# Cross-attention value products at four column positions of the array

**Trace summary.** One profiled execution on the slowest core, in us unless ns is written; L12 is line 12 of the kernel. 1 busy time (PEld: TensorE's weight loads), 2 busy tenths in 40 slices (PEclk: granted clock), 3 DMA queues, 4 the chain that ended last, 5 costly groups with the idle time before them and its releaser, 6 DMA issues.

```text
span 1150.4 us, 22445 instructions
## 1 busy us (share of the span) xinstructions
PE 1095.1 (95%) x7000; PEld 961.0 (84%) x7000; DVE 854.2 (74%) x2561; ACT 695.5 (60%) x1302; POOL 752.7 (65%) x811
## 2 busy tenths in 40 slices
PE   4899999999999999999999899999799999999996
PEld 3699999998999999999998778887578787877784
DVE  3788788877787888878777777776376777677764
ACT  3566666666666666666665565554456566656653
POOL 5778778877787788778777334442166566656664
PEclk8999999999999999999999899999899999999998
DMA  8400010010001001000000111121133333333431
GB/s 238 115 1 1 1 29 2 1 29 3 1 2 29 2 1 29 2 1 2 1 2 1 29 39 45 30 53 29 39 111 113 122 121 120 113 121 112 126 113 56
DMA packets 44170, 57.05 MB, mean 50 GB/s; under 512 B 6872, under 2 KB 20640, under 8 KB 44064
## 3 DMA queue, kind: packets, MB, share of 16 engines
q1 hardware_dynamic: 44064, 55.74, 16.3%
HBM read 46.80 MB, written 2.62 MB: 43 GB/s over the span
## 4 chain that ended last, share of the span: by engine, by line
PE 87%; DVE 4%; ACT 3%; POOL 2%; issue 2%; DMA 1%; SPq 0%; POOLq 0%; DVEq 0%; ACTq 0%
PE bank L1728 15%; PE bank L1559 15%; PE bank L1561 14%; PE bank L1560 14%; PE bank L1554 5%; PE bank L1715 4%; PE bank L1784 4%; PE bank L1701 3%; PE bank L1749 2%; PE bank L1693 2%; PE bank L1774 1%; PE bank L1770 1%; PE bank L1630 1%; POOL gated L873 1%; PE bank L1598 1%
## 5 line engine op out<-in xcount | busy, mean ns | idle before, releaser
L873 POOL TENSOR_TENSOR gated<-silu,spread 128x512 f32<-128x512 f32 x128 | 165.0, 1292 | 121.1 <-ACT silu L1132 104.3
L730 POOL TENSOR_TENSOR y_lo<-y,y_hi 128x512 fp32r<-128x512 f32 x96 | 122.7, 1278 | 117.8 <-ACT y_hi L925 117.8
L1728 PE MATMUL bank<-w,hid 128*128 128x128 f32 x1536 | 186.8, 275 | 1.2 <-DVE hid L1190 0.6
L1728 PEld LDWEIGHTS bank<-w,hid 128*128 128x128 f32 x1536 | 178.9, 192 | 2.4 <-DVE hid L1190 1.2
L932 ACT ACTIVATE leaky<-bank 128x512 f32<-128x512 f32 x192 | 114.9, 599 | 97.1 <-PE bank L1561 90.2
L1526 DVE TENSOR_TENSOR eh_lo<-bank,eh_hi 128x512 fp32r<-128x512 f32 x136 | 93.5, 688 | 66.6 <-ACT eh_hi L1122 66.1
L1190 DVE TENSOR_TENSOR hid<-bank,leaky 128x512 f32<-128x512 f32 x192 | 130.1, 680 | 4.8 <-ACT leaky L932 4.0
L1122 ACT ACTIVATE eh_hi<-bank 128x512 fp32r<-128x512 f32 x136 | 81.3, 598 | 71.2 <-DVE bank L1515 69.1
L923 ACT ACTIVATE y<-bank,ln_cols 128x512 f32<-128x512 f32 x96 | 75.2, 783 | 77.5 <-PE bank L1554 76.1
L1559 PE MATMUL bank<-y_hi,w_hi 128*128 128x512 f32 x240 | 104.5, 435 | 7.8 <-POOL y_lo L730 4.4
L1132 ACT ACTIVATE silu<-bank 128x512 f32<-128x512 f32 x136 | 81.1, 596 | 41.5 <-PE bank L1561 39.7
(11 more groups left out here) (254 smaller groups left out, 3111.0 us busy)
## 6 DMA issues: line engine op xcount, KB each, us to landing
spread<-comb_rows SPq DMA_DIRECT2D x256, 128.0 KB, 2.9
q_stack<-qp_hi SPq DMA_DIRECT2D x64, 64.0 KB, 2.0
q_stack<-qp_lo SPq DMA_DIRECT2D x32, 64.0 KB, 2.0
out_x<-final SPq DMA_DIRECT2D x8, 256.0 KB, 2.7
w_in<-in_L_attn_w SPq DMA_DIRECT2D x6, 256.0 KB, 2.7
w<-in_L_attn_w SPq DMA_DIRECT2D x6, 256.0 KB, 3.5
X<-in_x SPq DMA_DIRECT2D x2, 256.0 KB, 3.5
ctx_rows<-in_ctx SPq DMA_DIRECT2D x1, 512.0 KB, 11.2
```

Source lines behind the costliest of these rows:

```text
L730: pool.tensor_tensor(lo[:], y[:], hi[:].bitcast(F32), ALU.subtract).then_inc(s_lo, 1)
L873: pool.tensor_tensor(gated[:, at, :], silu[:, at, :], spread[:, p % SPREADS, :], ALU.mult).then_inc(mx["gated"], 1)
L1728: ins = pe.matmul(res_ps[:, t, :], hid[:, c, t * P:(t + 1) * P], w_2[par(n3)][:, c, :], start=(c == 0), stop=(c == FC - 1))
```

**Starting point.**

- median of 3 runs: 1152.49 us (1151.27 to 1153.47)
- profiled execution: 1152.17 us, span 1150.4 us
- PE busy: 1095.1 us (95% of the span)
- PE weight loads busy: 961.0 us (84%)
- DVE busy: 854.2 us (74%)
- ACT busy: 695.5 us (60%)
- POOL busy: 752.7 us (65%)
- chain that ended last: PE 87%, DVE 4%, ACT 3%, POOL 2%, issue 2%
- value products (L1784), 8 groups: 65.8 us of PE, in 256 records

**Computes.**

```python
qp = jnp.einsum('bld,ed->ble', q, Wq)
scores = jnp.einsum('bld,bmd->blm', qp, kv)          # 64 context rows per batch
idx = jnp.argmax(scores, axis=-1)
mem = jnp.take_along_axis(kv, idx[..., None], axis=1)
mkv = jnp.einsum('bld,ed->ble', mem, Wkv)
mk, mv = jnp.split(mkv, 2, axis=-1)                  # 8 wide each, shared by 16 heads
qh = qp.reshape(b, l, h, dh).transpose(0, 2, 1, 3)
logits = jnp.einsum('bhld,bmd->bhlm', qh, mk) * scale
attn = jax.nn.softmax(logits, axis=-1)
out = jnp.einsum('bhlm,bmd->bhld', attn, mv)
out = out.transpose(0, 2, 1, 3).reshape(b, l, d)
return jnp.einsum('bld,ed->ble', out, Wc)
```

**Change tried.** The value products of a pair take 32 stationary columns (16 of values, 16 of counts) in place of 128, and four pairs write to the four 32-row parts of one PSUM bank, a "side"; each side has four pairs and is done in one piece. The first side stands behind all logits of its group, ahead of the memory products; the second one in the next turn, behind the first product for the head maxima. Values and counts are then turned together, so that tokens lie on the partitions; DVE inverts the sums and multiplies there, and the quotients are turned back and copied for the projection. The zeroed columns of the stationary matrices are gone. Buffers keep their addresses, with spacers in the place of what was dropped.

```diff
 VW = 2 * XD
-HALF = DIM // 2
-VPAD = HALF - VW
-VALUES, COUNTS, VALUES_AGAIN = VPAD, VPAD + HALF, VPAD + 2 * HALF
-VCOLS = VALUES_AGAIN + HALF
+VCOLS = 2 * VW
+SIDE = XPAIRS // 2
...
-        low_half, high_half = slice(0, HALF), slice(HALF, DIM)
-        pair_sums = ((bank[:, 6, :], low_half, high_half), (bank[:, 7, :], high_half, low_half))
+        side_ps = (bank[:, 6, :], bank[:, 7, :])
...
-            def cross_weights_out(n, upper):
-
-                sums, rows, weights = pair_sums[upper]
-                act.wait_ge(cx["pv"], n.done(XPAIRS, (1 + upper) * (XPAIRS // 2)))
-                if upper == 0 and (n - 1).real:
-                    act.wait_ge(cx["proj"], (n - 1).done())
-                act.activation(xo_raw[rows, :], sums[rows, :], ACT.Copy)
-                act.activation(xo_t[rows, :], sums[weights, :], ACT.Copy).then_inc(cx["den"], 1)
-
-            def cross_widen(n):
-
-                act.wait_ge(cx["rden"], n.done())
-                act.activation(den_wide[:].rearrange("p t (h d) -> p t h d", d=XD),
-                               den_rec[:].unsqueeze(3).to_broadcast([P, GT, XH, XD]), ACT.Copy).then_inc(cx["dwide"], 1)
+            def cross_sums_out(n, side):
+
+                act.wait_ge(cx["pv"], n.done(2, side + 1))
+                act.activation(sums_s[side][:], side_ps[side], ACT.Copy).then_inc(cx["sums"], 1)
+
+            def cross_xo_out(n):
+
+                act.wait_ge(cx["xot"], n.done())
+                act.activation(xo_t[:], side_ps[1], ACT.Copy).then_inc(cx["xoc"], 1)
...
             def cross_act(i):
                 if (i - 2).real:
-                    cross_weights_out(i - 2, 1)
+                    cross_sums_out(i - 2, 1)
...
-                if (i - 2).real and not is_group(i - 2, last_group):
-                    cross_widen(i - 2)
...
+                if (i - 2).real and not is_group(i - 2, last_group):
+                    cross_xo_out(i - 2)
                 if i.real:
                     cross_blocks(i)
                 if n.real:
-                    cross_weights_out(n, 0)
+                    cross_sums_out(n, 0)
...
-                for at in (VALUES, VALUES_AGAIN):
-                    dve.tensor_tensor(hi[:, :, at:at + VW].rearrange("p b (m d) -> p b m d", m=2), seen, counts, ALU.mult)
+                dve.tensor_tensor(hi[:, :, 0:VW].rearrange("p b (m d) -> p b m d", m=2), seen, counts, ALU.mult)
...
-            def inverse(n):
-
-                dve.wait_ge(cx["dent"], n.done())
-                turned = den_ps().rearrange("p (t h d) -> p t h d", t=GT, d=XD)
-                dve.reciprocal(den_rec[:], turned[:, :, :, 0]).then_inc(cx["rden"], 1)
+            def cross_divide(n, side):
+
+                dve.wait_ge(cx["st"], n.done(2, side + 1))
+                values, sums = side_parts(side)
+                dve.reciprocal(den_rec[:, side].rearrange("p (k m) -> p k m", m=2),
+                               sums.rearrange("p k (m d) -> p k m d", m=2)[:, :, :, 0]).then_inc(cx["rden"], 1)
+                dve.wait_ge(cx["rden"], n.done(2, side + 1))
+                for t in range(GT):
+                    heads = slice(t * SIDE * 2, (t + 1) * SIDE * 2)
+                    ins = dve.tensor_tensor(xo_tok[:, t, side, :].rearrange("p (q m d) -> p q m d", q=SIDE, m=2),
+                                            values[:, t * SIDE:(t + 1) * SIDE, :].rearrange("p q (m d) -> p q m d", m=2),
+                                            den_rec[:, side, heads].rearrange("p (q m) -> p q m", m=2).unsqueeze(3).to_broadcast([P, SIDE, 2, XD]),
+                                            ALU.mult)
+                ins.then_inc(cx["xo"], 1)
...
                 if n2.real:
-                    inverse(n2)
+                    cross_divide(n2, 0)
...
                 if n2.real:
-                    dve.wait_ge(cx["rect"], n2.done())
-                    dve.tensor_tensor(xo_t[:], den_ps(), xo_raw[:], ALU.mult).then_inc(cx["xo"], 1)
+                    cross_divide(n2, 1)
...
-            def weighted(n, p):
-
-                pe.wait_ge(cx["exp"], n.done(XPAIRS, p + 1))
-                upper, q = divmod(p, XPAIRS // 2)
-                sums, at = pair_sums[upper][0], (COUNTS if upper else VALUES) - VW * q
+            def weighted(n, side):
+
+                pe.wait_ge(cx["exp"], n.done(XPAIRS, SIDE * (side + 1)))
+                if side == 0:
+                    pe.wait_ge(cx["vals"], n.done())
+                    if (n - 1).real:
+                        pe.wait_ge(cx["xo"], (n - 1).done(2, 1))
                 for b in range(GB):
                     cols = slice(b * SEQ, (b + 1) * SEQ)
-                    ins = pe.matmul(sums[:, cols], vals[n.slot(2)][:, b, at:at + DIM], prob_t[p % PROBS][:, cols],
-                                    start=(q == 0 and b == 0), stop=(q == XPAIRS // 2 - 1), skip_group_check=True)
+                    for q in range(SIDE):
+                        ins = pe.matmul(side_ps[side][VCOLS * q:VCOLS * (q + 1), cols], vals[n.slot(2)][:, b, :],
+                                        prob_t[SIDE * side + q][:, cols], start=True, stop=True, skip_group_check=True)
                 ins.then_inc(cx["pv"], 1)
 
-            def turn_sums(n):
-
-                summed = fixed(pe, n.done(2))
+            def turn_sums(n, side):
+
+                copied = fixed(pe, n.done(2, side + 1))
                 pe.wait_ge(ident_ok, 1)
-                pe.wait_ge(cx["den"], summed)
+                pe.wait_ge(cx["sums"], copied)
                 for t in range(GT):
-                    ins = pe.transpose(den_ps()[:, t * P:(t + 1) * P], xo_t[:, t * P:(t + 1) * P], ident[:])
-                ins.then_inc(cx["dent"], 1)
-
-            def turn_inverses(n):
-
-                widened = fixed(pe, n.done())
+                    ins = pe.transpose(side_ps[side][:, t * P:(t + 1) * P], sums_s[side][:, t * P:(t + 1) * P], ident[:])
+                ins.then_inc(cx["st"], 1)
+
+            def turn_xo(n):
+
+                divided = fixed(pe, n.done(2))
                 pe.wait_ge(ident_ok, 1)
-                pe.wait_ge(cx["dwide"], widened)
+                pe.wait_ge(cx["xo"], divided)
                 for t in range(GT):
-                    ins = pe.transpose(den_ps()[:, t * P:(t + 1) * P], den_wide[:, t, :], ident[:])
-                ins.then_inc(cx["rect"], 1)
+                    ins = pe.transpose(side_ps[1][:, t * P:(t + 1) * P], xo_tok[:, t].rearrange("p s n -> p (s n)"), ident[:])
+                ins.then_inc(cx["xot"], 1)
...
             def cross_pe(i):
...
                     log_max(n1, 0)
                 if n2.real:
-                    weighted(n2, XPAIRS - TAIL)
+                    weighted(n2, 1)
                 if n1.real:
                     if is_group(n1, first_group):
 
                         pe.wait_ge(s_x3, ITEMS)
                     log_max(n1, 1)
                 if n2.real:
-                    weighted(n2, XPAIRS - TAIL + 1)
+                    turn_sums(n2, 0)
                 if n1.real:
                     log_max(n1, 2)
-                if n2.real:
-                    weighted(n2, XPAIRS - TAIL + 2)
                 if i.real:
                     if n1.real:
 
@@ -1842,8 +1833,6 @@
                     expert_in(first_group, 0)
                 if n1.real:
                     log_max(n1, 3)
-                    if n2.real:
-                        turn_sums(n2)
                     logits_t(n1, 0, 0)
                     logits_t(n1, 1, 0)
                     maxed = fixed(pe, n1.done())
@@ -1863,29 +1852,22 @@
                     for p in range(4):
                         logits_t(n1, p, 1)
                         if p == 1 and n2.real:
-                            turn_inverses(n2)
+                            turn_sums(n2, 1)
                 if routes_first(i):
                     expert_in(first_group, 1)
                 if n1.real:
-                    for p in range(4, PV_LAG + 1):
+                    for p in range(4, XPAIRS):
                         logits_t(n1, p, 0)
                         logits_t(n1, p, 1)
-                    pe.wait_ge(cx["vals"], n1.done())
-                    if n2.real:
-                        pe.wait_ge(cx["den"], n2.done(2))
-                for p in range(XPAIRS - TAIL):
+                    weighted(n1, 0)
+                if i.real:
+                    cross_memory(i)
+                if n2.real and not is_group(n2, last_group):
+                    turn_xo(n2)
+
                     if n1.real:
-                        weighted(n1, p)
-                        if p + PV_LAG + 1 < XPAIRS:
-                            logits_t(n1, p + PV_LAG + 1, 0)
-                            logits_t(n1, p + PV_LAG + 1, 1)
-                    if i.real and p == MEMORY_AT:
-                        cross_memory(i)
-                    if n2.real and not is_group(n2, last_group) and p == PROJECT_AT:
-
-                        if n1.real:
```

(56 more changed lines are left out.)

**Effect.** About level: a run takes 0.48% more time than it did.

The changed kernel takes 1158.09 us (median of 18 runs, 1153.38 to 1165.31) against 1152.59 us before (median of 18, 1151.27 to 1155.49). The ratio is 1.0048, 95% interval [1.0037, 1.0060]: slower by about half a per cent. The runs of the changed kernel scatter almost three times as far as those of the kernel before, and the scatter goes with the mean granted clock: 0.981 in the fastest run, 0.969 to 0.971 in the four slowest.

A forecast was written before the change was run, and what follows sets the result against it. The cross stage was taken as bounded by a loop through all engines, PE's work filling its 19.9 us period; half-price value products and later memory products summed to +1.3 us for each of eight groups, +10 us: 1162 us, range 1146 to 1186.

The forecast's parts named there:

- the delay by the new order: Cross stage's loop: all logits and a whole side stand ahead of the memory products, which therefore start later.
- that overlap is only half: Value products on PE: eight pairs fall from 6.9 us of a group to 3.4 us, not 1.7.
- how large the delay is: Cross stage: memory products 1.5 us later; in sum about +1.3 us for each of eight groups, +10 us.
- idle time of the matrix engine (PE) costs nothing: PE in the cross stage: freed time just turns into idle time; no cost of idling was counted.
- The likeliest case: Value products at half price, a side at 1.7 us; forecast 1162 us, slower at 0.67.
- the strongest way to the other side: Value products overlap nearly fourfold, side 0.9 us, memory 0.7 later, maxima without gap: about 1147 us; faster 0.25.
- the limit argued from the order of issue: Value products on PE: two passes of one position follow each other, issue is in order, so only neighbours overlap.
- The maxima were to gain: Head maxima: about 0.5 us from an earlier start, as much lost to the side between; no gap if nearly fourfold.
- Without any overlap: Value products at four positions: a side takes 3.4 us, twice in the loop, sum about +35 us.
- Four more transposes: Added PE work in a group of the cross stage: four transposes, 0.6 us.

**Why the prediction was right about the direction and wrong about the way.**

The forecast was 1162 us (1146 to 1186), slower, with two chances in three. Measured were 1158.09 us, slower by 0.48% [0.37, 0.60]. Direction and range held. Of the steps, the delay by the new order held in kind; three did not hold: that overlap is only half, how large the delay is, and that idle time of the matrix engine (PE) costs nothing. In what follows a period is one turn of the cross stage's loop (one group of 512 tokens), a side is the value products of four of the eight pairs of heads (16 records in the trace), and the memory products are those that count the chosen context rows.

**The main cause of the outcome: the granted clock.** The value products got 3.4 times faster, PE's work no longer fills a period of the cross stage, and behind the waits that arise (0.7 to 0.8 us for the copied quotients of values and sums, mostly 1.4 to 1.9 us for the keys) the granted clock falls to 0.50 (1.2 GHz in place of 2.4), for 3.00 us in the period looked at, where the products stand for which the vector engine (DVE) waits. Periods at full clock take 19.6 to 19.8 us, periods with a fall 21.0 to 22.2. With constant products put into three of PE's waits, and nothing else changed, six of seven periods had the full clock and the kernel took 1151.31 us (ratio to before 0.9986 [0.9974, 0.9997]) in place of 1158.09. That is 6.8 us, more than the 5.5 us by which the change lost. The mean granted clock of a run was 0.985 to 0.989 with the waits filled and 0.969 to 0.981 without. With only the wait for the keys filled the clock still fell in four of seven periods, behind the wait for the quotients, and the time was 1155.16 us. The prediction had PE's idle time down as free, "freed PE time turns into idle time"; it didn't ask what idle time does to the clock. The Trainium skill, in "TensorE: Matmul & The Clock Gate", Part 1, tells of a gate with two levels that follows how busy PE has been, and its section on oscillation describes a kernel that is throttled again in each pass by its waits. The trace agrees: 1.00 and 0.50 are the levels that stretches show.

**Where the freed PE time went.** By the reasoning of the prediction, the gain is lost because a whole side of value products, and all logits, stand ahead of the memory products, from which keys, maxima and the next exponentials follow. This holds for the side; the logits were not moved by themselves. At full clock the second to the sixth period together last 98.8 us (with the three waits filled) against 100.0 before, although PE's value products cost a third. With the memory products put first and the side behind the projection, a period at full clock is 18.4 to 19.1 us in place of 19.8, and the kernel takes 1146.16 us (0.9949 [0.9932, 0.9966]): faster than before with the same columns, turns and divisions. So these are not what loses. The clock makes the change a loss; the order keeps it from being a gain.

**The step that failed: half overlap.** The likeliest case had a side at 1.7 us, since the two passes of an fp32 product have to follow each other at one position and issue is in order. Measured were 1.07 us for the 16 records of a side at full clock, against 3.62 us for the same products on 128 columns in the same order: 3.4-fold, near the "nearly fourfold" that was the strongest way to the other side. In the trace the records go in fours: with four positions, four more records add 0.22 us to the side, just what one more record adds on 128 columns. So the limit argued from the order of issue does not show. The Trainium skill ("TensorE: Matmul & The Clock Gate", Part 3, on measured speedup) has 2.38-fold for three column positions at 512 columns; the trace shows a gain of the same kind, 3.4-fold for four positions at 256 columns in fp32.

**The size of the loop's delay.** Memory products were forecast 1.5 us later; they came 0.7 us later (3.90 us behind the first exponential against 3.20). That is just what the forecast had for nearly fourfold overlap, and for that case it had about 1147 us. With six of seven periods at full clock the kernel took 1151.3 us, so the expected gain of that case, 5.6 us, is about 4 us too large. The maxima were to gain from an earlier start and from no gap. At full clock (the changed kernel's period that starts its exponentials at 753.06) the way from the memory products to the first maxima products is 5.93 us against 6.18, and from there to the next exponential 9.98 us against 10.58: together 0.85 us won, 0.7 of it eaten by the later start, and DVE still stands 0.44 us between the first two maxima, where the second side is. So 1162 came near the truth by luck, through errors of opposite sign: about 10 us of loop delay that isn't there (1.3 us for each of eight groups, though only seven periods follow one another), and about 7 us of half clock that was not in the sum.

**What was in no sum.** The last of the seven periods is 3.1 us shorter than before (19.60 us against 22.74). There the kernel before had its only fall, behind a wait of 2.03 us for an input of the experts. The first six are 7.2 us longer, and the rest of the span differs by 0.2 us.

**What the wide side would cost.** Without any overlap the sum was about +35 us. With 128 columns in the new order the kernel took 1188.65 us, 36 us over the 1152.6 us of before; its periods at full clock take 24.1 to 24.4 us against 20.0, and two with a fall 26.5. So the price of a side in its two places was about right, with an estimated 4 us of half clock beside it (two falls of 2.2 us): without the column positions this order is a bad one.

**Terms that held without weight.** Four more transposes and the division in eight parts don't lie on the path. The added transposes of the quotients and their copy end in PE's projection, behind which PE waits 1.78 us for the keys all the same; and the residual's addition on DVE starts at 740.13 in the trace after, with no wait, right behind the key parts.

**What to carry to other kernels.**

When a change frees time on a matrix engine that was nearly always busy (here 96% of a period), ask what its new waits do to its clock: compare the granted clock of single stretches, not the mean, and put useful work (here a side of value products, 12 us) into the longest wait. Packing four narrow products at four column positions gave 3.4-fold here, but a block that got cheap is still dear ahead of the products that start the next turn of the loop; a table of two by two, the new operation and the new order each undone by itself, shows this at once. To tell a loss by the clock from a loss by the order, fill the waits with work that nobody reads.

**What the runs showed of the hardware.**

- Four column positions with 128 rows, 32 columns and 256 moving fp32 columns: 16 records in 1.07 us at full clock, 1.94 us at half clock, against 3.62 us for 128 stationary columns at full clock. With four positions, four more records add 0.22 us; on 128 columns one more record does.
- The way back from four positions to 128 columns is not free. The last record of the side starts 0.38 us before the side's end, at 735.39, and the next product at 735.70, 0.31 us later. Behind a side on 128 columns it starts 0.02 us after the last record (725.02 against 725.00). The first record of that next product ends 0.61 us after the last record of the side began, against 0.40 us on 128 columns. By that difference the way back costs an estimated 0.2 us, twice a period.
- A single wait does not decide the clock. In the changed kernel the 1.78 us wait at 739.9 was followed by 0.50; another wait of its kind, 1.85 us long at 761.1, was not:

```profile
762.91 0.73 PE L1620 MATMUL bank<-keys,q_stack 128*128 128x256 f32 x4 [1.85 <-ACT keys L957]
763.58 1.07 PE L1777 MATMUL bank<-prob_t,vals 128*32 128x256 f32 x16
```

- With the wait for the keys filled, falls and full clock came by turns, a fall in every second period (0.92, 1.00, 0.92, 1.00, 0.92, 1.00, 0.92), with as many PE records (133) in each of the five middle ones. With 128 columns and the memory products first, each of the last five periods had 0.93, though PE was busy for 21.8 of 24.0 us in them. Why a wait of 0.78 us brings a fall there was not settled.
- The scatter goes with the falls: 1153 to 1165 us for the changed kernel, 1150 to 1153 us with the three waits filled.
